# Third edge pass of a graph network: edge tile by node run pairs, with the gather done by matmul instead of GpSimd

## The diff under test

L3's edge pass no longer goes over edge tiles but over 832 pairs of an edge tile and a run of 128 nodes (208 groups of four): as `dst` is sorted, 808 tiles and 25 runs give 808 + 25 - 1 pairs that can meet. `pair_tables` works out on the chip which tile and which run each pair has, and each pair's directions and `src` keys. The node table is loaded once into SBUF (`X`). In each group VectorE makes a second mask `ST` (node of the run equal to the edge's `dst`), and TensorE multiplies it with the run's rows of `X`, which puts the gathered rows in PSUM (`G4`); an edge whose `dst` lies outside the run gets zeros. GpSimd issues the scatters alone. Each tile's `src` and `dst` numbers and its features come by eight loads per group instead of three. The sum over the earlier equal sources, before four fused instructions, is one product and one reduction; the products go over two tiles at a time. The Q parts without a direction are plain copies. `direction_phase` no longer makes the six-column table. The accumulator tables and the layers before L3 stay as they are.

```diff
+class Pairs:
+    def __init__(self, S):
+        step = 2 * TG
+        self.count = -(-(S.tiles + S.node_tiles - 1) // step) * step
+        self.doubles = self.count // step
+        self.groups = self.count // TG
+        self.chunks = -(-self.count // P)
...
+def pair_tables(nc, T, D, S, V):
...
+                for k in range(V.tile_chunks):
+                    nc.vector.tensor_scalar(below[:, k, :], un[:, :], end[:, k:k + 1], None, ALU.is_gt).then_inc(s["placed"], 1)
...
+                    c.link(nc.vector.tensor_scalar(tr[:, h * half:(h + 1) * half], TB[h][:, 0:half], float(S.tiles - 1), None, ALU.min))
...
+                for c in range(V.chunks):
+                    pool.indirect_dma_start(meta[:, c, :], None, D["meta3"], bass.IndirectOffsetOnAxis(at[:, c:c + 1], 0)).then_inc(T["few_in"], 16)
...
+def pair_pass(nc, T, D, S, V, L, attrT, wA_dram, wB_dram, table, agg):
...
+        X = sb("X", [P, S.node_tiles, width])
...
+        W4 = T["psum"][:, 2 * 512:4 * 512].rearrange("p (t c) -> p t c", c=256)
+        G4 = T["psum"][:, 6 * 512:8 * 512].rearrange("p (t c) -> p t c", c=256)
...
+                def load(g, b):
+                    _, tiles = nc.values_load_multi_w_load_instructions(T["pair_tile"][0:1, bass.ds(g * TG, TG)], engines=[mybir.EngineType.SP], min_val=0, max_val=S.tiles - 1)
+                    for j, t in enumerate(tiles):
+                        h, q = j // 2, j % 2
+                        sp.dma_start(row[b][:, j, :], D["rows2"][bass.ds(t, 1), :].partition_broadcast(P)).then_inc(row_in[b], 16)
+                        sp.dma_start(at[b][h * K:(h + 1) * K, q * P:(q + 1) * P], attrT[bass.ds(t, 1), :, :].rearrange("o k e -> (o k) e")).then_inc(at_in[b], 16)
...
+                sp.dma_start(X[:, :, :], table.rearrange("(t p) f -> p t f", p=P)).then_inc(s["x_loaded"], 16)
...
-                def gather(i, b):
-                    pool.wait_ge(s["index_ready"], i * 2 + b + 1)
-                    pool.sem_inc(T["past"], 1)
-                    for t in range(TG):
-                        pool.indirect_dma_start(G[b][:, t, :], None, table, bass.IndirectOffsetOnAxis(mi[b][:, t:t + 1], 0)).then_inc(gathered[b], 16)
...
-                with pool.Fori(0, last) as i:
+                with pool.Fori(0, V.doubles) as i:
                     for b in range(2):
-                        gather(i + 1, b)
-                        scatter(i, b)
...
+                def select(c, g, i, b):
+                    dve.wait_ge(row_in[b], 16 * TG * i + 16 * TG)
+                    c.link(nc.vector.tensor_tensor(ST[b][:, :, :], row[b][:, :, P:2 * P],
+                                                   T["pair_id"][:, bass.ds(g * TG, TG)].unsqueeze(2).to_broadcast([P, TG, P]), ALU.is_equal))
+                    dve.sem_inc(s["st_ready"], 1)
+                def same(c, g, b):
+                    c.link(nc.vector.tensor_tensor(Sk[b][:, :, :], row[b][:, :, 0:P],
+                                                   T["pair_key_i"][:, bass.ds(g * TG, TG)].unsqueeze(2).to_broadcast([P, TG, P]), ALU.is_equal))
+                    dve.sem_inc(s["s_ready"], 1)
+                    dve.sem_inc(row_free[b], 1)
+                    c.link(nc.vector.tensor_tensor(junk[:, :, :], Sk[b][:, :, :], T["lower"][:, :].unsqueeze(1).to_broadcast([P, TG, P]), ALU.mult))
+                    c.link(nc.vector.reduce_sum(rep[:, :], junk[:, :, :], AX.X))
+                    c.link(nc.vector.scalar_tensor_tensor(off[b][:, :], rep[:, :], 0.5, T["pair_spare"][:, bass.ds(g * TG, TG)], ALU.is_gt, ALU.mult))
+                def prepare(c, g, b):
+                    dve.wait_ge(s["x_ready"], tile(g, TG))
+                    dve.wait_ge(s["copied"], g + 1)
+                    v = G4[:, :, NS:width]
+                    def direction(k):
+                        return T["pair_y"][:, k - 1:k + 2, bass.ds(g * TG, TG)].rearrange("p k t -> p t k").unsqueeze(3).to_broadcast([P, TG, 3, NV])
+                    c.link(nc.vector.tensor_tensor(three(t1[:, :, :]), three(v[:, :, 0:96]), direction(1), ALU.mult))
+                    nc.vector.tensor_tensor(three(t2[:, :, :]), three(v[:, :, NV:4 * NV]), direction(3), ALU.mult)
+                    c.link(nc.vector.tensor_tensor(t1[:, :, 0:NV], t1[:, :, 0:NV], t1[:, :, NV:2 * NV], ALU.add))
+                    c.link(nc.vector.tensor_tensor(Q[b][:, :, D0:B0], t1[:, :, 0:NV], t1[:, :, 2 * NV:3 * NV], ALU.add))
+                    c.link(nc.vector.tensor_tensor(three(t1[:, :, :]), three(v[:, :, 2 * NV:5 * NV]), direction(2), ALU.mult))
+                    dve.sem_inc(s["turned_out"], 1)
+                    c.link(nc.vector.tensor_tensor(Q[b][:, :, X0:MSG], t2[:, :, :], t1[:, :, :], ALU.subtract))
+                def products(g, b, h):
+                    dve.wait_ge(s["w_ready"], tile(g, 2 * h + 2))
+                    dve.wait_ge(s["q_ready"], tile(g, 2 * h + 2))
+                    two = slice(2 * h, 2 * h + 2)
+                    w, q, p = W4[:, two, 0:W], Q[b][:, two, :], prod[:, two, :]
+                    nc.vector.tensor_tensor(p[:, :, 0:B0], w[:, :, 0:B0], q[:, :, 0:B0], ALU.mult)
+                    nc.vector.tensor_tensor(p[:, :, B0:C0].rearrange("p t (k c) -> p t k c", c=NS), w[:, :, B0:B0 + NS].unsqueeze(2).to_broadcast([P, 2, 3, NS]),
+                                            q[:, :, B0:C0].rearrange("p t (k c) -> p t k c", c=NS), ALU.mult)
+                    for j in range(2):
+                        ins = nc.vector.tensor_tensor(p[:, j, C0:MSG].rearrange("p (m k c) -> p m k c", k=3, c=NV),
+                                                      w[:, j, B0 + NS:W].rearrange("p (m c) -> p m c", c=NV).unsqueeze(2).to_broadcast([P, 2, 3, NV]),
+                                                      q[:, j, C0:MSG].rearrange("p (m k c) -> p m k c", k=3, c=NV), ALU.mult)
+                    ins.then_inc(s["p_ready"], 1)
+                def index(c, g, b):
+                    dve.wait_ge(s["msg_ready"], tile(g, 0))
+                    c.link(nc.vector.tensor_tensor(idx[b][:, :], off[b][:, :], T["pair_key"][:, bass.ds(g * TG, TG)], ALU.add))
+                    dve.sem_inc(s["idx_ready"], 1)
+                def group(c, i, b, more=True):
+                    g, nb, ni = i * 2 + b, 1 - b, i + b
+                    prepare(c, g, b)
+                    if more:
+                        select(c, g + 1, ni, nb)
+                    products(g, b, 0)
+                    index(c, g, b)
+                    products(g, b, 1)
+                    if more:
+                        dve.wait_ge(s["agg_ready"], tile(g, 0))
+                        same(c, g + 1, nb)
...
+                def copies(g, b):
+                    act.wait_ge(s["x_ready"], tile(g, TG))
+                    act.wait_ge(s["p_ready"], 2 * g - 2)
+                    nc.scalar.activation(Q[b][:, :, A0:D0], G4[:, :, 0:NS], ACT.Copy)
+                    nc.scalar.activation(Q[b][:, :, C0:X0], G4[:, :, NS:FEAT], ACT.Copy).then_inc(s["copied"], 1)
+                def scaled(g, b, t):
                     if t == 0:
-                        act.wait_ge(in_loaded[b], 48 * i + 48)
-                        act.wait_ge(gathered[b], fetched + 16 * TG * i + 16 * TG)
-                        act.wait_ge(s["p_ready"], 2 * TG * i)
-                    nc.scalar.activation(q[:, A0:D0], g[:, 0:NS], ACT.Copy, scale=e[:, 0:1])
+                        act.wait_ge(s["copied"], g + 1)
+                    q = Q[b][:, t, :]
                     for k in range(3):
-                        nc.scalar.activation(q[:, B0 + NS * k:B0 + NS * (k + 1)], g[:, 0:NS], ACT.Copy, scale=e[:, k + 1:k + 2])
-                    nc.scalar.activation(q[:, C0:X0], g[:, NS:FEAT], ACT.Copy, scale=e[:, 0:1]).then_inc(s["q_ready"], 1)
+                        ins = nc.scalar.activation(q[:, B0 + NS * k:B0 + NS * (k + 1)], q[:, A0:D0], ACT.Copy, scale=T["pair_y"][:, k, bass.ds(tile(g, t), 1)])
+                    ins.then_inc(s["q_ready"], 1)
...
+                def rows_of_nodes(g, b, first=False):
+                    _, nodes = nc.values_load_multi_w_load_instructions(T["pair_nodes"][0:1, bass.ds(g * TG, TG)], engines=[mybir.EngineType.PE], min_val=0, max_val=S.node_tiles - 1)
+                    pe.wait_ge(s["st_ready"], g + 1)
+                    if not first:
+                        pe.wait_ge(s["turned_out"], g)
+                        pe.wait_ge(s["copied"], g)
+                    for t, n in enumerate(nodes):
+                        nc.tensor.matmul(G4[:, t, 0:width], ST[b][:, t, :], X[:, bass.ds(n, 1), :].rearrange("p o f -> p (o f)"), start=True, stop=True).then_inc(s["x_ready"], 1)
...
+                def group(i, b):
+                    g, nb, ni = i * 2 + b, 1 - b, i + b
+                    hidden(g + 1, ni, nb)
+                    rows_of_nodes(g + 1, nb)
+                    for h in range(2):
+                        sums(g, b, 2 * h)
+                        sums(g, b, 2 * h + 1)
...
```

(180 more changed lines are left out.)

148 lines of the change are left out of this document (105 added, 43 removed).

## The program it belongs to

```python
s = s @ W_nl0; v = einsum('nmi,mk->nki', v, W_nl1)      # node table
sh1 = sqrt(3) * edge_attr_3 / norm(edge_attr_3)
w0..w4 = split(relu(edge_attr_64 @ W_fc1) @ W_fc2)      # 224 weights of an edge
xs, xv = s[dst], v[dst]                                  # gather by dst (sorted)
out0a = w0*xs;  out0b = w3*(xv . sh1)/sqrt(3)
out1a = (w1*xs) sh1;  out1b = w2*xv;  out1c = w4*cross(xv, sh1)/sqrt(2)
agg = segment_sum(concat(out...), src) / 32              # scatter by src (random)
```

## The kernel as it stood

| what | value |
|---|---|
| median of three runs | 10503.36 us (10499.61 to 10514.3) |
| profiled execution: own time | 10510.55 us |
| profiled execution: span | 10508.8 us |
| mean granted TensorE clock | 0.712 |
| busy share of the span: PE, PEld, DVE, ACT, POOL | 61%, 39%, 64%, 33%, 56% |

### Its profile

How to read it: one execution, slowest core, us unless ns; L and a number is a source line. 1 busy time by engine, 2 the same in 40 slices (tenths; PEclk the granted TensorE clock), 3 DMA queues, 4 the chain that set the end, 5 groups by cost and what they waited for, 6 DMA issues and landing times. The chain is left out here.

```text
span 10508.8 us, 191151 instructions
## 1 busy us (share of the span) xinstructions
PE 6373.7 (61%) x41678; PEld 4150.5 (39%) x41678; DVE 6675.3 (64%) x20210; ACT 3415.5 (33%) x11851; POOL 5894.3 (56%) x5392
## 2 busy tenths in 40 slices
PE   5777636777722677777777750334566666666664
PEld 2444433555521566666666640101222222222222
DVE  4777744666634788888888853454346666666664
ACT  1000011000000455555555530101135555555553
POOL 2777753777740556656555630002148888888883
PEclk6888866666655788888888875555567777777776
DMA  2555552444454333333333331554357787778876
GB/s 70 152 152 153 151 159 59 115 115 115 116 104 32 80 83 83 84 83 84 83 83 84 83 71 45 155 159 86 97 111 143 144 143 144 143 142 144 143 142 156
DMA packets 1104712, 1179.95 MB, mean 112 GB/s; under 512 B 336369, under 2 KB 940236, under 8 KB 1104278
## 3 DMA queue, kind: packets, MB, share of 16 engines
q0 software_dynamic: 341248, 645.24, 31.2%
q1 hardware_dynamic: 510934, 409.76, 13.8%
q10 hardware_dynamic: 252480, 124.41, 4.4%
HBM read 716.45 MB, written 465.60 MB: 112 GB/s over the span
## 5 line engine op out<-in xcount | busy, mean ns | idle before, releaser
L953 PE MATMUL psum<-L3e_prod,L3e_S 128*128 128x480 f32 x1616 | 1163.8, 842 | 937.6 <-ACT L3e_msg L915 891.6
L1261 POOL DMA_INDIRECT msg_Gs<-table_s,msg_mi x808 | 820.4, 1015 | 1158.9 <-DMA msg_y<-direction 972.6
L799 POOL DMA_INDIRECT agg<-L3e_msg,L3e_idx x808 | 1315.5, 1628 | 246.4 <-issue 212.9
L550 POOL DMA_INDIRECT L1u_G<-table_short,L1u_mi x912 | 895.1, 981 | 434.6 <-issue 253.0
L550 POOL DMA_INDIRECT L0u_G<-table_short,L0u_mi x912 | 901.0, 988 | 423.4 <-issue 243.0
L790 POOL DMA_INDIRECT L3e_G<-table,L3e_mi x808 | 800.4, 991 | 520.4 <-DVE L3e_mi L821 271.7
L1262 POOL DMA_INDIRECT msg_Gd<-table_d,msg_mi x808 | 842.3, 1042 | 273.7 <-issue 273.7
L953 PEld LDWEIGHTS psum<-L3e_prod,L3e_S 128*128 128x128 f32 x1616 | 382.6, 270 | 1425.0 <-issue 1283.9
L1537 PE MATMUL psum<-msg_wl,msg_RT 128*128 128x128 f32 (+1 forms) x4848 | 870.2, 328 | 58.3 <-ACT msg_RT L1438 54.1
L1537 PEld LDWEIGHTS psum<-msg_wl,msg_RT 128*128 128x128 f32 (+1 forms) x4848 | 804.5, 241 | 123.4 <-ACT msg_RT L1438 94.7
L915 ACT ACTIVATE L3e_msg<-psum 128x480 f32<-128x480 f32 x808 | 457.1, 566 | 1133.6 <-DMA agg<-L3e_msg,L3e_idx 1118.7
(11 more groups left out here) (448 smaller groups left out, 16835.4 us busy)
## 6 DMA issues: line engine op xcount, KB each, us to landing
partial<-L0u_acc SPq DMA_DIRECT2D x228, 320.0 KB
values<-msg_V ACTq DMA_DIRECT2D x202, 320.0 KB
L3e_row<-in_src_row SPq DMA_DIRECT2D x202, 256.0 KB
partial_count<-L1u_acc SPq DMA_DIRECT2D x228, 226.0 KB
att_V<-values ACTq DMA_DIRECT2D x456, 80.0 KB, 2.3
att_V<-values SPq DMA_DIRECT2D x456, 80.0 KB, 2.4
msg_at<-in_attr SPq DMA_DIRECT2D x202, 130.0 KB
L3e_at<-in_pair SPq DMA_DIRECT2D x202, 128.0 KB
```

Source lines behind the costliest of these rows:

```text
L550: pool.indirect_dma_start(G[m][:, j, :], None, table, bass.IndirectOffsetOnAxis(mi[m][:, j:j + 1], 0)).then_inc(gathered[m], 16)
L799: pool.indirect_dma_start(agg[t], bass.IndirectOffsetOnAxis(idx[b][:, t:t + 1], 0), msg[t][:, :], None, compute_op=ALU.add).then_inc(added ...
L953: nc.tensor.matmul(AGG[t % 2][:, 0:msg_w], Sk[b][:, t, :], prod[t][:, :], start=True, stop=True).then_inc(s["agg_ready"], 1)
L1261: pool.indirect_dma_start(Gs[b][:, t, :], None, table_s, bass.IndirectOffsetOnAxis(mi[b][:, t:t + 1], 0)).then_inc(gathered[b], 16)
```

## A guess before measuring

The prediction took GpSimd's queue to bound L3's edge pass, then VectorE at 10.5 us per group; 422 us saved in the loop, less exposed table set-up, left about 375 us: 10,130 us, range 9950 to 10,330 us.

## On the chip

New time over old: 0.9646, so faster.

The changed kernel takes 10136.48 us (median of 4 runs, 10135.76 to 10139.23) against 10508.83 us before: ratio 0.9646, 95% interval 0.9629 to 0.9663, 372 us less. The profiled execution after took 10139.23 us with a span of 10137.5 us.

A forecast was written before the change was run, and what follows sets the result against it.

The forecast's parts named there:

- GpSimd's issue sets the 12.9 us of a group before: L3's edge pass before: four gathers of 0.99 us, four scatters of 1.63 us, about 0.30 us issue behind each.
- After the change VectorE sets the group, at 10.5 us: L3's edge pass after: VectorE expected to limit each group at 10.5 us, close above TensorE and DMA.
- VectorE's 10.5 us are 9.1 us of instructions and 1.4 us of links: VectorE per group: masks, sums, preparation, products and small passes 9.1 us; links, loop ends, dynamic addresses an estimated 1.4 us.
- TensorE needs 10.0 us at the old clock: TensorE per group after the change: 8.3 us busy before plus 1.7 us of new matmuls, at clock 0.71.
- The four new matmuls: TensorE per group: four added matmuls of 224 columns, claimed to take 1.7 us at the present clock.
- The rival in which TensorE stays at the lower level: TensorE waits behind the masks at clock 0.5: 14.2 us per group, kernel about 10,890 us; slower given 0.09.
- DMA needs 8.5 us: DMA per group after the change: queue 0 about 6.0 us, queue 1's loads up from 1.5 to about 2.5 us.
- The loop saves 422 us: L3's edge loop: 202 groups taking 2606 us become 208 groups taking 2184 us, 422 us less.
- 45 us of set-up are exposed: Ahead of L3's loop: node table some 20 us and pair tables some 25 us, not hidden.
- the 25 us guessed for the pair tables: Set-up ahead of L3's loop: making the pair tables claimed to expose some 25 us, a guess.
- The load of the node table into SBUF, put at 20 us: Set-up ahead of L3's loop: loading 2.9 MB at 144 GB/s claimed to expose some 20 us.

## Afterwards

### Why the prediction was right in its sum, and where its terms were off

The main cause of the gain of 372 us: the gathers no longer take issue time on GpSimd's queue, which set L3's edge pass. A group is four edge tiles before the change and four pairs of an edge tile and a run of 128 nodes after it. With the gathers put back into the changed kernel as work that nothing reads, the group went from 10.53 to 12.96 us and the kernel from 10136 to 10660 us, above the kernel before. The mechanism was forecast rightly; that the time was met within 6 us is luck in part, since errors of its terms cancelled twice, as shown below.

- *GpSimd's issue sets the 12.9 us of a group before.* Right. Besides that run, the kernel before without its gathers (and with stale node rows) fell from 10525 to 9805 us.

- *After the change VectorE sets the group, at 10.5 us.* Right: 10.53 us. With three passes fewer on VectorE the kernel took 9777 us, 360 us less. Four more matmuls per group on TensorE changed nothing (10136.42 us), and loads cut from 640 to 256 KB per group changed nothing (10136.68 us). The sign in the trace is VectorE's list of waits: 1.8 us of 1500 for other engines, the rest of the list (222.6 us) for its own previous instruction.

- *VectorE's 10.5 us are 9.1 us of instructions and 1.4 us of links (waits for its own results), loop ends and addresses.* Both terms were mis-sized, and the errors cancelled. VectorE is busy 395.64 us of 500, which is 8.3 us per group, and idle 2.2 us. The instructions came out too long mainly because the prediction added durations of passes that overlap where nothing waits between them: the durations add up to 8.9 us in the changed kernel too. In the timeline of the changed kernel (start us, us, engine, operation) the start of the 192-column product is followed by that of the 384-column one after 0.28 us, though it lasts 0.36 us.

```profile
8615.93 0.36 DVE L963 TENSOR_TENSOR L3p_prod<-psum,L3p_Q 128x192 f32<-128x192 f32 x1 [0.29 <-DVE L3p_ST L928]
8616.21 0.55 DVE L964 TENSOR_TENSOR L3p_prod<-psum,L3p_Q 128x384 f32<-128x384 f32 x1
```

  The idle time came out too short because the five listed waits for its own result leave VectorE idle 0.2 to 0.5 us each on average, 1.6 us per group. Taking four such waits out of each group, with the same passes, gave 9879 us, 258 us less. The Trainium skill, "VectorE: DVE Perf Modes", section "The DRAIN you can't avoid", says of eight tensor copies, timed with a semaphore after each and after the last alone, that "the semaphore costs nothing extra here". The run without four of them differs: for the chain of this kernel they cost 1.28 us per group, and the measurement decides. The same page of the Trainium skill, section "The TRN2 errata — SBUF-src ops pay a fixed extra latency per instruction", gives (N + 151)/0.96 ns for an fp32 `tensor_tensor` add of N columns, 691 ns at 512, and an estimate by it is 557 ns at 384. The trace agrees for this kernel's two-operand passes, with 692 ns for the node mask of 512 columns and 557 ns for a preparation pass of 384.

- *TensorE needs 10.0 us at the old clock, less if the clock rises.* It is busy 8.6 us (409.23 of 500 us): the granted clock went from 0.71 to 0.91 when TensorE's busy share went from 65% to 82%. It is a mean of stretches at 1.2 and 2.4 GHz: the same node-row matmul shows 353 ns at its median and 737 ns at most. The four new matmuls were put too low, at 1.7 us; they are busy 2.3 us per group (323.2 us in 1500), even at the higher clock. The rival in which TensorE stays at the lower level and the kernel takes 10,890 us did not come about.

- *DMA needs 8.5 us.* It shows 8.8 (0.84 of 10.53): queue 0, which carries GpSimd's indirect DMAs, 6.2 against 6.0 forecast, and queue 1, which carries the loads, 2.6 against 2.5.

- *The loop saves 422 us, and 45 us of set-up are exposed.* The loop saved 408.5 us. The set-up was mis-sized: from the table's last store to the first scatter it is 67.7 us longer. The step that failed is the 25 us guessed for the pair tables. The load of the node table into SBUF, put at 20 us, landed 11.3 us after its issue; but it is issued only 71.8 us after that store, as the pair tables take a chain of whole-width passes and small gathers on engines that wait for each other. This was more than made good by a term that the prediction left out, although the change lists it: `direction_phase` ahead of L2 no longer makes and stores its six-column table. L2 starts its loads only when that phase's stores have landed, at 3212.9 instead of 3249.1 us; its first load of the directions comes at 3393.2 instead of 3429.3 us, and the last store of L3's node table 29.6 us earlier. The two come to +38 us instead of +45.

Where the rest of the possible gain went: with the gathers gone and nothing in their place a group takes 9.33 us. The replacement costs 1.20 us more for each of 208 groups (250 us), six more groups (56 us), and the 38 us outside the loop: 344 of the 720 us that the gathers were worth. By this sum 376 us remain; 372 were measured.

### What to carry to other kernels

When one queue's issue time sets a stage, moving work off it gains only down to the next chain, so price that chain by starts in the timeline, not by summed durations: overlaps make it shorter, and waits for an engine's own results make it longer. An engine that was 79% busy and waited for almost nobody but itself was the limit here; the cheapest next step was then to take out those waits that protect nothing that follows at once (258 us). Follow a diff to every stage that it touches: here 68 us of new set-up and 30 us saved ahead of an earlier layer were each larger than the loop's error of 13 us.

### What the runs showed of the hardware that was not expected

The DMA engines' busy share is no fixed price. The same four scatters per group show 6.2 us of queue 0 in the changed kernel (58.7% of 10.53 us), 6.7 us when the other loads were cut (64.0%), and 7.7 us in the kernel before without its gathers (82.8% of 9.33 us). The share was 0.98 at 149 GB/s in that kernel and 0.98 at 184 GB/s in the one without the cross product. With gathers of 459 KB per group put back as work that nothing reads, the engines' busy time rose from 8.8 to 11.0 us per group, but the share stood at 0.85, as the group grew as well. Why the price varies was not tried. The granted clock of TensorE was higher in most runs with a busier TensorE, but not in strict order: in the kernel before it was 0.71 at a busy share of 65%, without its gathers 0.85 at 73%; in the changed kernel 0.91 at 82%, with the gathers put back 0.81 at 78%, with four waits fewer in each group 0.94 at 89%, without the cross product 0.97 at 91%, with the node-row matmuls twice 0.98 at 89%. In that last run the busy time of TensorE rose by only 0.8 us per group, although the added matmuls alone were busy 2.3 us (324.1 us in 1500): the mean matmul of the sums went from 628 to 579 ns.
